# A graph layer's step reordered around two alternating banks, with 24 of 24 groups' tiles picked by TensorE in place of 22

## The edit

`PER_BODY` goes from 22 to 24, so that every step has the 13 pieces of one pick. The two banks `z1_ps` and `z2_ps` become `z_ps[0]` and `z_ps[1]`: both layers of group v use bank v % 2. On TensorE the sum of group g-1's messages (with the key spread and the lot's matmuls) moves from the end of step g-1 to behind the transposes of step g. On VectorE the picks whose pieces end in this step come first, then bias and pair, and the window's sum is added last. On ScalarE the second silu of a group moves to the start of the next step. The reading of the lot waits for an earlier window.

```diff
--- before.py
+++ after.py
@@ -66,10 +66,10 @@
     LOTS = BODIES - 1
     LAST_T = NT - LOTS * LT
     SETTLED = 4
-    LOT_READ, LOT_SUM, LOT_SILU, LOT_MEAN, LOT_SQ, LOT_STD, LOT_NORM, LOT_STORE = 8, (9, 10), 11, 12, 13, 21, 22, 23
+    LOT_READ, LOT_SUM, LOT_SILU, LOT_MEAN, LOT_SQ, LOT_STD, LOT_NORM, LOT_STORE = 8, (9, 10), 12, 12, 13, 21, 22, 23
     LOT_LOAD = 2
     LH = LT // 2
-    assert LN % B == 0 and LT % 2 == 0 and LAST_T == T and LT < T and SETTLED <= LOT_READ
+    assert LN % B == 0 and LT % 2 == 0 and LAST_T == T and LT < T and SETTLED <= LOT_READ - 2
 
     QF = FULL // P
     QR = FULL - QF * P
@@ -77,7 +77,7 @@
 
 
 
-    PER_BODY = 22
+    PER_BODY = 24
     PICKED = T - 1
     PARTS = 2
     ROW_SETS = 3
@@ -126,6 +126,10 @@
     for n in range(PICKS):
         for r in range(ROUNDS):
             READ_IN.setdefault(read_in(n, r), []).append((n, r))
+
+    def ended_by(g, n, r):
+
+        return spot(ended(n, r)) <= g
 
     def picked(g):
         return g in PICK_OF
@@ -231,8 +235,8 @@
 
 
         in_ps = pb("in_ps", (2,))
-        z1_ps = pb("z1_ps")
-        z2_ps = pb("z2_ps")
+        z_ps = [pb("z_ps0"), pb("z_ps1")]
+        z1_ps, z2_ps = z_ps
         agg_ps = pb("agg_ps")
         pick_ps = [pb(f"pick_ps{i}") for i in range(PICK_BANKS)]
 
@@ -611,11 +615,11 @@
 
             def first_silu(k, v):
                 act.wait_ge(s_z1, done(k, v))
-                nc.scalar.activation(h_T[:, :], z1_ps[:, :], ACT.Silu, bias=b1_col[:, :]).then_inc(s_h, 1)
+                nc.scalar.activation(h_T[:, :], z_ps[v % 2][:, :], ACT.Silu, bias=b1_col[:, :]).then_inc(s_h, 1)
 
             def second_silu(k, v):
                 act.wait_ge(s_biased, done(k, v))
-                nc.scalar.activation(z2_ps[:, :], z2_ps[:, :], ACT.Silu, bias=zero_col[:, :]).then_inc(s_msg, 1)
+                nc.scalar.activation(z_ps[v % 2][:, :], z_ps[v % 2][:, :], ACT.Silu, bias=zero_col[:, :]).then_inc(s_msg, 1)
 
             act.wait_ge(s_flag, 1)
             general = act.value_load(flags_i[0:1, 0:1], min_val=0, max_val=1)
@@ -636,14 +640,14 @@
             def step(g):
                 k, u = g // B, g % B
                 with_lot = 0 < k < BODIES
+                second_silu(0, g)
                 first_silu(0, g + 1)
                 if g + 2 <= FULL:
                     copy_inputs(0, g + 2)
                 if g + LEAD <= FULL:
                     place_ea(0, g + LEAD, tail=g + LEAD == FULL)
-                second_silu(0, g + 1)
                 if with_lot and u == LOT_READ:
-                    act.wait_ge(s_added, done(0, g))
+                    act.wait_ge(s_added, done(0, g - 2))
                     read_lot(k - 1, k - 1)
                 if with_lot and u == LOT_SILU:
                     update(lots, k - 1, LT)
@@ -663,9 +667,9 @@
                 copy_inputs(0, 0)
                 first_silu(0, 0)
                 copy_inputs(0, 1)
-                second_silu(0, 0)
                 for g in range(FULL):
                     step(g)
+                second_silu(0, FULL)
                 with act.If(late == 1):
                     redo(LOTS)
             with act.Else():
@@ -807,7 +811,7 @@
 
 
                 dve.wait_ge(s_z2, done(k, v))
-                z2 = z2_ps[:, :].rearrange("p (k f) -> p k f", f=H)
+                z2 = z_ps[v % 2][:, :].rearrange("p (k f) -> p k f", f=H)
                 nc.vector.tensor_add(z2, z2, b2_rep[:, :].unsqueeze(1).to_broadcast([P, T, H])).then_inc(s_biased, 1)
 
             def pair_messages(k, v, tail=False):
@@ -816,19 +820,19 @@
                 if tail:
                     for tile in range(TT, T):
                         at = tile % HT * P + tile // HT * H
-                        ins = nc.vector.memset(z2_ps[:, at:at + H], 0.0)
+                        ins = nc.vector.memset(z_ps[v % 2][:, at:at + H], 0.0)
                     ins.then_inc(s_cut, 1)
                     dve.wait_ge(s_cut, 1)
-                nc.vector.tensor_reduce(every[:, :], z2_ps[:, :].rearrange("p (k f) -> p f k", f=H),
+                nc.vector.tensor_reduce(every[:, :], z_ps[v % 2][:, :].rearrange("p (k f) -> p f k", f=H),
                                         AX.X, ALU.add).then_inc(s_every, 1)
                 dve.wait_ge(s_every, done(k, v))
                 dve.wait_ge(s_beyond, v // CH + 1)
-                messages = z2_ps[:, :].rearrange("p (c a f) -> p c a f", a=2, f=H)
+                messages = z_ps[v % 2][:, :].rearrange("p (c a f) -> p c a f", a=2, f=H)
                 nc.vector.tensor_mul(messages, messages,
                                      beyond[:, v // CH % 2, v % CH, :].rearrange("p (a c) -> p c a", a=2).unsqueeze(3).to_broadcast([P, HT, 2, H])
                                      ).then_inc(s_masked, 1)
                 dve.wait_ge(s_masked, done(k, v))
-                nc.vector.tensor_reduce(pair[:, v % 2, 1, :], z2_ps[:, :].rearrange("p (k f) -> p f k", f=H),
+                nc.vector.tensor_reduce(pair[:, v % 2, 1, :], z_ps[v % 2][:, :].rearrange("p (k f) -> p f k", f=H),
                                         AX.X, ALU.add).then_inc(s_other, 1)
                 dve.wait_ge(s_other, done(k, v))
                 nc.vector.tensor_sub(pair[:, v % 2, 0, :], every[:, :], pair[:, v % 2, 1, :]).then_inc(s_pair, 1)
@@ -922,23 +926,28 @@
             def step(g):
                 k, u = g // B, g % B
                 with_lot = 0 < k < BODIES
+                for n, r in READ_IN.get(g, ()):
+                    if ended_by(g, n, r):
+                        pick(n, r)
                 add_bias(0, g + 1)
-                if with_lot and u == LOT_READ + 1:
-                    dve.wait_ge(lots.read, k)
-                add_messages(0, g)
+                pair_messages(0, g + 1, tail=g + 1 == FULL)
+                for n, r in READ_IN.get(g, ()):
+                    if not ended_by(g, n, r):
+                        pick(n, r)
+                if g in FIND_IN:
+                    find_rows(FIND_IN[g])
+                dve.wait_ge(s_agg, done(0, g))
+                if g + LEAD <= FULL:
+                    prepare(0, g + LEAD, tail=g + LEAD == FULL)
+                if g in ROWS_IN:
+                    make_rows(ROWS_IN[g])
                 if with_lot and u in LOT_SUM:
                     half = LOT_SUM.index(u)
                     add_term(lots, k - 1, half * LH, half * LH + LH, agg_ps[:, UPD.start:UPD.start + LH * H],
                              k * 2 - 1 + half, 1)
-                if g + LEAD <= FULL:
-                    prepare(0, g + LEAD, tail=g + LEAD == FULL)
-                pair_messages(0, g + 1, tail=g + 1 == FULL)
-                if g in ROWS_IN:
-                    make_rows(ROWS_IN[g])
-                if g in FIND_IN:
-                    find_rows(FIND_IN[g])
-                for n, r in READ_IN.get(g, ()):
-                    pick(n, r)
+                if 0 < (g + 1) // B < BODIES and (g + 1) % B == LOT_READ:
+                    dve.wait_ge(lots.read, (g + 1) // B)
+                add_messages(0, g)
                 if with_lot and u == LOT_MEAN:
                     mean(lots, k - 1, LT, k * 16)
                 if with_lot and u == LOT_SQ:
@@ -1069,19 +1078,21 @@
             def first_layer(k, v):
                 pe.wait_ge(s_win[v % NW], k * (16 * (B // NW)) + 16 * (v // NW + 1))
                 pe.wait_ge(s_in_c, done(k, v))
-                nc.tensor.matmul(z1_ps[0:H, :], w_in[:, v % NW, :], in_T[:, 0, :], start=True, stop=True)
-                nc.tensor.matmul(z1_ps[H:P, :], w_in[:, v % NW, :], in_T[:, 1, :], start=True, stop=True).then_inc(s_z1, 1)
-
-            def by_edges():
+                if v >= 2:
+                    wait_for_pair(k, v - 2)
+                nc.tensor.matmul(z_ps[v % 2][0:H, :], w_in[:, v % NW, :], in_T[:, 0, :], start=True, stop=True)
+                nc.tensor.matmul(z_ps[v % 2][H:P, :], w_in[:, v % NW, :], in_T[:, 1, :], start=True, stop=True).then_inc(s_z1, 1)
+
+            def by_edges(to):
 
                 for c in range(HT):
-                    last = nc.tensor.matmul(z2_ps[:, c * P:(c + 1) * P], h_T[:, c * P:(c + 1) * P], w2_bd[:, :],
+                    last = nc.tensor.matmul(to[:, c * P:(c + 1) * P], h_T[:, c * P:(c + 1) * P], w2_bd[:, :],
                                             start=True, stop=True)
                 return last
 
             def second_layer(k, v):
                 pe.wait_ge(s_h, done(k, v))
-                by_edges().then_inc(s_z2, 1)
+                by_edges(z_ps[v % 2]).then_inc(s_z2, 1)
 
             def spread_keys(n):
 
@@ -1134,24 +1145,28 @@
                                             start=True, stop=True)
                 last.then_inc(of.z3, by)
 
-            def step(g):
+            def sum_up(g):
+
                 k, u = g // B, g % B
-                first_layer(0, g + 1)
-                if g + 2 <= FULL:
-                    transpose_inputs(0, g + 2)
-                pieces(g)
                 wait_for_pair(0, g)
```

(23 more changed lines are left out.)

## What the kernel has to compute

```python
m_in = concatenate([x[src], x[dst], edge_attr], axis=-1)   # 64 + 64 + 16
h = silu(m_in @ W1 + b1)
messages = silu(h @ W2 + b2)
agg = segment_sum(messages, dst, num_segments=12500)
upd = silu(concatenate([x, agg], axis=-1) @ W3 + b3)
out = layernorm(x + upd, axis=-1, eps=1e-5)
```

## Where the time went without the edit

| | before |
|---|---|
| time, median of 3 runs | 3503.9 us (3503.03 to 3505.17) |
| profiled execution: time; span | 3504.56 us; 3502.7 us |
| granted TensorE clock, mean | 0.994 |
| busy PE / DVE / ACT / POOL | 3335.1 / 2789.0 / 1059.3 / 2626.6 us |
| share of the span | 95% / 80% / 30% / 75% |
| chain of waits that ended last | POOL 31%, PE 28%, issue 11%, DVE 3%, DMA 2% |

### Profiler output for the unedited kernel

One profiled execution on the slowest core, in us unless ns is written; L12 is line 12 of the kernel. 1 busy time (PEld: TensorE's weight loads), 2 busy tenths in 40 slices (PEclk: granted clock), 3 DMA queues, 4 the chain that ended last, 5 costly groups with the idle time before them and its releaser, 6 DMA issues.

```text
span 3502.7 us, 55765 instructions
## 1 busy us (share of the span) xinstructions
PE 3335.1 (95%) x19180; PEld 2572.1 (73%) x19180; DVE 2789.0 (80%) x4834; ACT 1059.3 (30%) x1714; POOL 2626.6 (75%) x2785
## 2 busy tenths in 40 slices
PE   4999999999999999999999999999999999999996
PEld 3777777777777777777777777777777777777774
DVE  5788888888888788878878787788877888787786
ACT  3322233322333232232322323223232322323223
POOL 7777777777777777777777777777777777777775
PEclk9999999999999999999999999999999999999998
DMA  7112121221212122122221222112121221222211
GB/s 178 36 36 47 36 42 36 44 40 35 49 36 42 35 42 42 35 42 42 38 40 35 44 40 42 35 35 49 35 42 35 42 42 36 42 42 38 39 29 31
DMA packets 323693, 149.52 MB, mean 43 GB/s; under 512 B 213054, under 2 KB 278623, under 8 KB 323414
## 3 DMA queue, kind: packets, MB, share of 16 engines
q0 software_dynamic: 88800, 91.11, 14.6%
q1 hardware_dynamic: 232774, 54.48, 7.3%
q10 hardware_dynamic: 1840, 0.34, 0.1%
HBM read 136.09 MB, written 9.62 MB: 42 GB/s over the span
## 4 chain that ended last, share of the span: by engine, by line
POOL 31%; PE 28%; issue 11%; DVE 3%; DMA 2%; DVEq 0%; POOLq 0%; ACT 0%; ACTq 0%
POOL edge_in L519 31%; PE pick_ps L1117 18%; PE in_ps L1055 4%; PE z_ps L1078 3%; DMA edge_in<-in_x_dram,src_i 2%; PE z_ps L1072 2%; DVE edge_in L797 1%; PE agg_ps L1100 1%; DVE rows_T L864 0%; DVE z_ps L811 0%; DVE z_ps L827 0%; DVE pair L831 0%; DVE every L822 0%; DVE kept L880 0%; DVE sums L842 0%
## 5 line engine op out<-in xcount | busy, mean ns | idle before, releaser
L519 POOL DMA_INDIRECT edge_in<-in_x_dram,src_i x2775 | 2625.4, 946 | 847.4 <-issue 822.6
L1117 PE MATMUL pick_ps<-parts,rows_T 128*128 128x512 f32 (+1 forms) x9100 | 2139.6, 389 | 20.3 <-DVE kept L880 11.1
L1117 PEld LDWEIGHTS pick_ps<-parts,rows_T 128*128 128x128 f32 x9100 | 1628.3, 188 | 384.3 <-issue 20.4
L618 ACT ACTIVATE z_ps<-z_ps,zero_col 128x512 f32<-128x512 f32 x391 | 258.9, 662 | 2204.0 <-DVE z_ps L811 2204.0
L811 DVE TENSOR_TENSOR z_ps<-z_ps,b_rep 128x512 f32<-128x512 f32 x391 | 273.4, 699 | 542.5 <-PE z_ps L1078 542.4
L1055 PEld LDWEIGHTS in_ps<-ident,edge_in 128*128 128x128 f32 x3128 | 338.1, 142 | 410.5 <-issue 317.8
L1055 PE MATMUL in_ps<-ident,edge_in 128*128 128x128 f32 x3128 | 426.4, 280 | 85.2 <-DMA edge_in<-in_x_dram,src_i 55.5
L610 ACT COPY in_T<-in_ps 128x1024 f32<-128x1024 f32 x391 | 396.2, 1013 | 157.2 <-PE in_ps L1055 155.4
L1078 PEld LDWEIGHTS z_ps<-w_bd,h_T 128*128 128x128 f32 x3128 | 408.5, 192 | 42.5 <-DVE pair L834 11.4
L1078 PE MATMUL z_ps<-w_bd,h_T 128*128 128x128 f32 x3128 | 416.2, 276 | 9.3 <-DVE pair L834 9.3
L1072 PE MATMUL z_ps<-in_T,w_in 128*64 128x512 f32 x782 | 407.2, 602 | 1.2 <-ACT in_T L610 1.2
(11 more groups left out here) (104 smaller groups left out, 1120.5 us busy)
## 6 DMA issues: line engine op xcount, KB each, us to landing
edge_in<-in_x_dram,src_i POOLq DMA_INDIRECT x2775, 2.5
ea<-in_edge_attr_dram SPq DMA_DIRECT2D x48, 512.0 KB
w_in<-node_terms SPq DMA_DIRECT2D x391, 12.0 KB
node_terms<-h_T SPq DMA_DIRECT2D x12, 256.0 KB
node_terms<-lot_T SPq DMA_DIRECT2D x12, 256.0 KB, 2.5
y<-in_x_dram SPq DMA_DIRECT2D x15, 192.0 KB, 3.0
term<-node_terms SPq DMA_DIRECT2D x15, 192.0 KB
out_dram<-y SPq DMA_DIRECT2D x15, 192.0 KB
```

The costliest lines, as they stand in the source:

```text
L519: pool.indirect_dma_start(out=edge_in[:, to_slot, t, XS], out_offset=None, in_=x[:, :], in_offset=bass.IndirectOffsetOnAxis(ap=indices[:, ...
L1117: last = nc.tensor.matmul(pick_ps[at % PICK_BANKS][:, 0:(b - a) * H], rows_T[:, n % ROW_SETS, c, :], parts[:, j, a:b, :].rearrange("p k f ...
```

## Forecast, written ahead of the run

TensorE was taken to bound: from the first pick at 105.6 us, 382 steps x 8.88 = 3392 us, then 25 for five steps without picks, about 9 and about 25, gave 3557 us; predicted 3560, range 3530 to 3600.

## On the chip

Change in run time: +5.4%.

| | before | after |
|---|---|---|
| time, median | 3503.59 us (8 runs) | 3691.49 us (3691.11 to 3693.19, 8 runs) |
| ratio | | 1.0537, 95% interval 1.0525 to 1.0548 |
| span; granted TensorE clock (mean) | 3502.7 us; 0.994 | 3688.8 us; 0.996 |
| TensorE busy | 3335.1 us, 95% | 3620.2 us, 98% |
| VectorE busy | 2789.0 us, 80% | 2823.8 us, 77% |

A forecast was written before the change was run, and what follows sets the result against it.

The forecast's parts named there:

- The direction and what bounds: Whole kernel: slower by 1.6%, chance 0.88, with TensorE's step of 8.88 us above GpSimd's new 8.76.
- The picks' price: TensorE's picking matmuls: 226 ns each, 26 a step in place of 24, adding 2 x 0.226 us to 8.43.
- the reordering shortens none of its work: TensorE's step: the new order saves no work and its waits were already zero, so two more matmuls make 8.88 us.
- A small term: TensorE, after the steps with picks: a lot's matmuls, about 9 us in all.
- 24 picks in either order cost TensorE the same: TensorE's step: waits already zero before the change, so reordering gains nothing and 26 picking matmuls give 8.88 us.
- the way to the other side: Extra matmuls hidden or a TensorE transition 0.15 us shorter: GpSimd bounds again, 3464 to 3480 us; faster had chance 0.08.
- VectorE would stay below TensorE: VectorE's step: 7.37 us of work, with waiting and every pick some 8.5 us; past 8.9, up to 3600 us.

## Looking back

### Why the prediction was wrong

**The direction and what bounds were right.** The forecast was 3560 us, with 3530 to 3600 as its range; the measured time is 3691.5, against 3503.6 before. It said that GpSimd bounds before (2775 gathers at 946 ns and 305 ns of idle time each), that 32 gathers less would help it by 40 us, and that TensorE, with 26 picking matmuls a step in place of 24, would pass it. So it came out: TensorE's share of the chain that ended last went from 28% to 97%, GpSimd issues 2743 gathers, and its idle time rose from 847 to 973 us. The picks' price was right too: 26 take 5.90 us, 227 ns each, where 226 was reckoned with. With everything else as changed, the kernel took 3506.8 us with 22 picks a body and 3691.5 with 24, with TensorE holding over 90% of the chain in both: 184.7 us for 32 picks, 5.8 us each.

**The step that failed: "the reordering shortens none of its work".** That sentence was used as if the reordering also added none. TensorE's step was put at 8.88 us (8.43 before, and two more picking matmuls) and is 9.23. The missing 0.35 us, times 382 steps, is 134 us, and that is the miss (3691 - 3557). The matmuls are the same; their neighbours are not. A small term was low as well and doesn't decide: the matmuls for the complete node tiles, put at about 9 us in all, lengthen 30 steps by 0.66 us each, 20 us.

**The main cause of the measured outcome** has two parts. The change costs 187.9 us. With the window sum put back directly ahead of the first layer, all else as in the changed kernel, the time was 3567.4 us: 124 us, two thirds of the loss, come from where the sum stands on TensorE. The remaining 64 us are what the rest of the change costs, with two further picks a body for TensorE, which now bounds. In that kernel the step was 8.90 us, close to the 8.88 that the forecast had for the whole change. The first layer and the window sum are the only two jobs of a step that run as pairs of 64-column matmuls, by the shapes 128*64 of the rows. Before they were neighbours; the change put 128-column work on both sides of each. The added time lies at those borders, from start to start: second layer to the next job 0.98 us for 0.81, window sum to the next 0.25 for 0.15. The 1.01 for 0.97 from the first layer to the transposes, a border that was there before, belongs to the first layer's first matmul (0.64 us for 0.61). The two shares of the loss are not independent: with 22 picks a body the same order on TensorE cost nothing that can be told (3506.8 us), since idle time took it up.

**How far the mechanism is shown.** That position is the cause is shown by the move of the sum. That the added semaphore waits aren't is shown as well: with them moved into the stream of picks the step stayed at 9.23 us and the time was 3703.5 us, the 12 us more coming from one step in eight, in which they weren't yet met there. That the columns matter at all is shown by spare work between the two rounds of a pick: as two 64-column matmuls it made the kernel 69 us slower than as one 128-column matmul, 0.18 us a pick. Two matmuls against one doesn't explain that: 0.10 us of it lies ahead of the first of them. The weight loads point to the columns: where 64 and 128 columns meet, the first load starts only with its matmul, 1 to 3 ns ahead, and 27 to 230 ns ahead at the other borders. That the whole 0.32 to 0.33 us a step is the price of switching the array's columns twice more is inferred; the one direct pair gives 0.18, and why it is less stays open. It may depend on what is ahead of and behind the switch: the way into the first layer grew by 0.21 us, that into the spare work by 0.10.

The page "TensorEngine Tiling (Array Packing)" of the Trainium skill, section "Key Properties", says that changing the tiling mode, and not just the tile, drains TensorE. The traces agree with that rule: the job behind the second layer starts 0.98 us after it in place of 0.81 once it is a 64-column one, the time grew only where 64-column and 128-column work meet, and none of it is listed as idle.

**What the reorder did buy.** The forecast held that 24 picks in either order cost TensorE the same. They don't: the kernel before with 24 picks a body and nothing else changed took 3855.6 us, 164 us more than the changed one. There the second round of each pick waited for a PSUM bank that VectorE reads last in its step: a pick took 6.46 us in the step looked at, for 5.90, and 196.7 us of idle time is listed ahead of the picks in all. The new order, in which VectorE makes the picks first, has no such wait (0.0 us ahead of the picks). So for 24 picks the two banks and the new order on VectorE and ScalarE are worth having, and the new place of the sum on TensorE is not: with the first and without the second, the kernel took 3567.4 us, 288 us less than in the old order. The forecast took a step at 22 picks without waits as proof that 24 would wait for nothing; where it looked at VectorE, it asked only how much work a step holds, not when in the step the bank comes free.

**VectorE and the way to the other side.** That VectorE would stay below TensorE was right, but not just below: it was put at some 8.5 us a step, and it waits for the picks' matmuls for 470 us in all, 1.2 us a step of 9.23, so that its chain of work is about 8.0 us long. That the added matmuls might be hidden, or a transition on TensorE get 0.15 us shorter, with 3464 to 3480 us, was not borne out: no matmul of a pick came cheaper, and the transitions got longer by 0.32 us a step.

**Why the order alone looked free.** With the banks and the order but 22 picks a body the kernel took 3506.8 us, ratio 1.0009 with an interval of 0.9999 to 1.0019. TensorE was busy 3435 us in place of 3335, and its idle time fell from 168 us to 71. The 100 us went into time in which TensorE had waited, most of it ahead of the transposes (85 us before, 9 then); with two picks more a body no such time was left, and all of the cost showed.

### What to carry to other kernels

When matmuls are reordered on a TensorE that is nearly full, don't cost them by their own durations alone: take start-to-start times between neighbours, and try to keep jobs that use half the array's columns next to each other; here parting two of them cost 0.32 to 0.33 us a step. A part of a change that measures as free may only be filling slack, so look at the engine's busy time as well as the time of the whole. And before adding work to an engine, ask at which point of its partner's step the buffers come free: here a step at 22 picks without a wait had no room for 24 in the old order, which was 288 us slower than the best order tried (3855.6 - 3567.4).

### What the runs showed of the hardware

- The cost where 64-column and 128-column matmuls meet is not listed as idle time: in the changed kernel TensorE counts as busy for 98% of the span. It shows in start-to-start differences, 0.32 us a step, and in the busy time of two kernels with the same matmuls, 3620.2 us against 3494.3 with the two 64-column jobs next to each other.
- Where 64 and 128 columns meet, the first weight load starts 1 to 3 ns ahead of its matmul; at the other borders of the step it starts 27 to 230 ns ahead.
- One 128-column matmul with 48 moving columns (two records in the trace) in the middle of a stream of 512-column ones cost 0.23 us (3780.1 - 3691.5 = 88.6 us over 382 picks), as much as a picking matmul with 512 columns (0.226, one record). Two of 64 columns in its place cost 0.41 us (157.9 us over 382).
- Semaphore waits that are already met cost nothing measurable ahead of a matmul here: with two of them taken from the front of the first layer and of the sum and put among the picks, the step stayed at 9.23 us wherever they were met. Where they weren't, in every eighth step, the picks took about 0.28 us longer.
